# The last norm of three chains through ScalarE, with a new order of calls on every engine

**Profile.** The page is one execution under the profiler, slowest core; times in us unless marked ns, Lnnn a source line. Parts: engine busy times, 40 slices in busy tenths (PEclk is TensorE's granted clock), DMA queues, the critical chain, the costliest instruction groups (busy, mean ns, idle before and its releaser), DMA issues.

```text
span 154.4 us, 3312 instructions; the slowest of 8 cores (151.9 to 154.4 us)
## 1 busy us (share of the span) xinstructions
PE 140.6 (91%) x1218; PEld 130.7 (85%) x1218; DVE 99.3 (64%) x253; ACT 104.8 (68%) x246; POOL 86.3 (56%) x116
## 2 busy tenths in 40 slices
PE   5998999969999999999999999999999999998500
PEld 5997889667899799999999999999999999997200
DVE  6369999896986231945912551623994857684893
ACT  3175996896668699984766758698674488777300
POOL 7506349966596969897299098003530200358960
PEclk9999999999999999999999999999999999999965
DMA  5899602020003770000000000000000000000224
GB/s 96 216 322 331 130 0 70 21 54 0 0 22 78 246 240 36 0 4 0 0 0 4 0 0 4 0 2 0 6 0 0 0 4 0 0 0 4 68 68 136
DMA packets 3999, 8.35 MB, mean 54 GB/s; under 512 B 656, under 2 KB 2448, under 8 KB 3600
## 3 DMA queue, kind: packets, MB, share of 16 engines
q1 hardware_dynamic: 3984, 8.14, 18.5%
HBM read 6.30 MB, written 1.05 MB: 48 GB/s over the span
## 4 chain that ended last, share of the span: by engine, by line
PE 88%; DVE 7%; issue 2%; ACT 1%; POOL 0%; DVEq 0%; POOLq 0%; ACTq 0%
PE bank L339 40%; PE bank L343 19%; PE bank L458 5%; PE bank L351 5%; PE bank L570 4%; PE bank L370 4%; PE bank L482 3%; PE bank L469 2%; PE bank L552 2%; DVE res L1381 2%; DVE st L1213 1%; PE bank L561 1%; DVE res L1369 1%; DVE res L1388 1%; ACT scratch L742 1%
## 5 line engine op out<-in xcount | busy, mean ns | idle before, releaser
L1025 POOL TENSOR_SCALAR rstd<-mv 128x2 f32<-128x2 f32 x16 | 5.8, 362 | 34.5 <-DVE mv L1222 34.2
L1068 POOL TENSOR_TENSOR hT_lo<-scratch,hT_hi 128x512 fp32r<-128x512 f32 x8 | 10.7, 1340 | 16.7 <-ACT hT_hi L832 16.7
L339 PE MATMUL bank<-xT_hi,w_hi 128*128 128x256 f32 x64 | 17.5, 295 | 0.0
L339 PE MATMUL bank<-xT_hi,w_lo 128*128 128x256 f32 x64 | 16.7, 283 | 0.0
L1228 DVE TENSOR_TENSOR xT_lo<-bank,xT_hi 128x512 fp32r<-128x512 f32 x12 | 8.2, 686 | 12.7 <-ACT xT_hi L812 7.0
L339 PE MATMUL bank<-w_hi,hT_hi 128*128 128x256 f32 x64 | 16.0, 289 | 0.0
L826 ACT ACTIVATE scratch<-bank,cols 128x256 f32<-128x256 f32 x32 | 13.3, 468 | 3.5 <-PE bank L343 2.0
L339 PE MATMUL bank<-w_lo,hT_hi 128*128 128x256 f32 x64 | 15.7, 283 | 0.0
L343 PE MATMUL bank<-xT_lo,w_hi 128*128 128x256 f32 x64 | 13.0, 284 | 0.0
L1213 DVE BATCH_NORM_STATS2 st<-res 128x6 f32<-128x256 f32 x32 | 12.0, 417 | 0.7 <-DMA res<-x 0.4
L339 PEld LDWEIGHTS bank<-w_hi,hT_hi 128*128 128x128 f32 x64 | 12.2, 191 | 0.1
(11 more groups left out here) (125 smaller groups left out, 457.6 us busy)
## 6 DMA issues: line engine op xcount, KB each, us to landing
res<-x SPq DMA_DIRECT2D x4, 256.0 KB, 6.6
raw_b<-w SPq DMA_DIRECT2D x1, 1024.0 KB, 10.1
raw_a<-w SPq DMA_DIRECT2D x1, 1024.0 KB, 6.8
raw_b<-w_net SPq DMA_DIRECT2D x1, 1024.0 KB, 5.9
out<-res SPq DMA_DIRECT2D x8, 128.0 KB, 1.8
rows<-row_vectors SPq DMA_DIRECT2D x1, 768.0 KB, 12.8
kT<-scratch SPq DMA_DIRECT2D x12, 64.0 KB, 2.1
raw_a<-wvo SPq DMA_DIRECT2D x1, 512.0 KB, 7.1
```

The lines of the kernel that those rows point to most:

```text
L339: mm(dst, lhs(t, a), rhs(t, b), start=(n == 0 and b + a == 0), stop=False)
L1068: nc.gpsimd.tensor_tensor(h[1], hf[g][:, k % 2], h[0].bitcast(F32), ALU.subtract)\
```

**Timings so far.**

| what | value |
|---|---|
| time, median of 3 runs | 155.23 us (154.97 to 155.65) |
| profiled execution: its own time, and the span of its slowest core | 156.31 us, 154.4 us |
| TensorE busy | 140.6 us, 91% of the span |
| ScalarE, VectorE, GpSimd busy | 104.8, 99.3, 86.3 us |
| chain that ended last: TensorE, VectorE, issue | 88%, 7%, 2% |
| `bn_stats` of one tile on VectorE (L1213) | 417 ns |
| ScalarE pass over 128x256 from a bank (L826) | 468 ns |

**Reference program.**

```python
x = _L0_gnn_ref(x, adj, ...)      # attention and MLP, D = 256, F = 1024
for k in range(2):
    q = x @ Wq[k].T + bq[k]
    kk = x @ Wk[k].T + bk[k]
    attn = softmax(where(mask, -1e10, q @ kk.T / sqrt(128)))
    ctx = where(mask, 0, attn) @ x @ Wc[k].T
    m = mean(x + ctx); v = var(x + ctx)
    x = (x + ctx - m) * rsqrt(v + 1e-5) * ln_g[k] + ln_b[k]
```

**Modification.** Chains 0, 1 and 2 of the last norm are now normalised by ScalarE as `res * rstd + shift`, where GpSimd makes the root and `shift = -mean * root`. The gain and bias rows of chains 0 and 1 stay on GpSimd and those of chain 2 are on VectorE. Chain 3 keeps its way. The lists of calls have a new order throughout; only their ends, and the move of one load, are shown.

The new passes:

```diff
+            def l_hat_pass(g):
+
+                act.wait_ge(l_shift[g], 1)
+                for t in range(TILES):
+                    nc.scalar.activation(res[:, g, t], res[:, g, t], ACT.Identity, bias=shift[:, g, t:t + 1],
+                                         scale=rstd[:, g, t:t + 1]).then_inc(l_hat[g], 1)
...
-            def l_norm(g, l):
-
-                root(g, f"l{l}", centred=True)
-                pool.wait_ge(rstd_ready[g], 2 * NORM[f"l{l}"])
+            def l_shifted_root(g):
+
+                root(g, "l1", centred=True)
+                pool.wait_ge(rstd_ready[g], 2 * NORM["l1"])
 
                 nc.gpsimd.tensor_tensor(spare_p[:], minus_half[:, 0:1], minus_half[:, 0:1], ALU.add)
-                for t in range(TILES):
-                    last = nc.gpsimd.tensor_scalar(res[:, g, t], res[:, g, t], neg_mean[:, g, t:t + 1],
-                                                   rstd[:, g, t:t + 1], ALU.add, ALU.mult)
-                last.then_inc(l_normed[g], 1)
-                for row, op, done, by in ((lg_row[l], ALU.mult, l_normed, 1), (lb_row[l], ALU.add, l_x, TILES)):
-                    pool_normed[g] += 1
-                    pool.wait_ge(l_normed[g], pool_normed[g])
-                    nc.gpsimd.tensor_tensor(res[:, g], res[:, g], row.rearrange("p (t d) -> p t d", t=1)
-                                            .to_broadcast([P, TILES, D]), op).then_inc(done[g], by)
+                nc.gpsimd.tensor_tensor(shift[:, g], neg_mean[:, g], rstd[:, g], ALU.mult).then_inc(l_shift[g], 1)
+
+            def l_rows(g):
+
+                pool.wait_ge(l_hat[g], TILES)
+                nc.gpsimd.tensor_tensor(res[:, g], res[:, g], wide(lg_row[1]), ALU.mult).then_inc(l_normed[g], 1)
+                pool.wait_ge(l_normed[g], 1)
+                nc.gpsimd.tensor_tensor(res[:, g], res[:, g], wide(lb_row[1]), ALU.add).then_inc(l_x[g], TILES)
...
+            def l_rows(g):
+
+                for t in range(TILES):
+                    dve.wait_ge(l_hat[g], t + 1)
+                    tt(res[:, g, t], res[:, g, t], lg_row[1], ALU.mult).then_inc(l_normed[g], 1)
+                for t in range(TILES):
+                    dve.wait_ge(l_normed[g], t + 1)
+                    tt(res[:, g, t], res[:, g, t], lb_row[1], ALU.add).then_inc(l_x[g], 1)

```

The loads (SyncE):

```diff
 
+            load_2()
             move_k(1)
             move_k(2)
             move_k(3)
-            load_2()
             load_l()
```

The end of the list of TensorE:

```diff
+            l_turn_p(1, 1)
             l_mix(3, 0)
-            l_qk(1, 1)
-            l_xw(1, 1)
+            l_qk(2, 1)
+            l_xw(2, 1)
             l_turn_p(0, 1)
-            l_scores(1, 1)
-            l_qk(2, 1)
+            l_scores(2, 1)
             l_mix(0, 1)
-            l_xw(2, 1)
-            l_turn_p(1, 1)
             l_turn(3, 1)
-            l_scores(2, 1)
             l_mix(1, 1)
+            l_turn_p(2, 1)
             l_qk(3, 1)
             l_xw(3, 1)
             l_scores(3, 1)
-            l_turn_p(2, 1)
             l_mix(2, 1)
             l_turn_p(3, 1)
             l_mix(3, 1)
```

Of ScalarE:

```diff
+            l_copy_p(0, 1)
             l_copy_xw(2, 1)
             l_exps(2, 1)
+            l_hi(3, 1)
+            l_copy_p(2, 1)
             l_copy_qk(3, 1)
+            l_hat_pass(0)
             l_copy_xw(3, 1)
-            l_copy_p(2, 1)
             l_exps(3, 1)
             l_copy_p(3, 1)
+            l_hat_pass(1)
+            l_hat_pass(2)
```

Of GpSimd:

```diff
-            l_norm(0, 1)
-            l_norm(1, 1)
-            l_root(2, 1)
+            l_shifted_root(0)
+            l_shifted_root(1)
+            l_rows(0)
+            l_shifted_root(2)
+            l_rows(1)
             l_root(3, 1)
```

Of VectorE:

```diff
             norm_join(1)
+            l_front(3, 1)
             l_total(2, 1)
-            l_front(3, 1)
             l_residual(2, 1)
             l_stats(2, 1)
+            norm_join(2)
             l_total(3, 1)
-            norm_join(2)
-            l_centre(2, 1)
             l_residual(3, 1)
             l_stats(3, 1)
             norm_join(3)
-            l_scale(2, 1)
+            l_rows(2)
             l_centre(3, 1)
             l_scale(3, 1)
```

More of the change, by code:

```diff
@@ L160, in gnn_kernel @@
         rstd = sb("rstd", [P, CHAINS, TILES])
+        shift = sb("shift", [P, CHAINS, TILES])
         top = sb("top", [P, CHAINS, TILES, H])
@@ L202, in gnn_kernel @@
         l_normed = chain_sems("l_normed")
+        l_shift = chain_sems("l_shift")
+        l_hat = chain_sems("l_hat")
         l_x = chain_sems("l_x")
@@ L248, in heads, with wide @@
             return a.rearrange("p (h k) -> p h k", h=H)
+        def wide(row):
+            return row.rearrange("p (t d) -> p t d", t=1).to_broadcast([P, TILES, D])
         def spread(a):
@@ L598, in _ @@
             a_out(0)
+            a_scores(2, 1)
             a_turn_p(1, 0)
             a_turn_p(1, 1)
-            a_scores(2, 1)
+            a_qk(3, 0)
             a_values(1)
-            a_qk(3, 0)
             a_qk(3, 1)
@@ L609, in _ @@
             m_up(0, 0)
-            m_up(0, 1)
             a_scores(3, 0)
             a_scores(3, 1)
+            m_up(0, 1)
             m_turn(1)
@@ L615, in _ @@
             m_up(0, 3)
+            m_up(1, 0)
             a_turn_p(2, 1)
-            m_up(1, 0)
             m_up(1, 1)
@@ L620, in _ @@
             m_up(1, 2)
+            m_up(1, 3)
+            m_down(0, 0)
             a_out(2)
-            m_down(0, 0)
-            m_up(1, 3)
             m_down(0, 1)
             m_down(1, 0)
+            l_turn(0, 0)
+            m_down(1, 1)
             m_turn(2)
+            l_qk(0, 0)
+            l_turn(1, 0)
+            l_xw(0, 0)
             a_turn_p(3, 0)
-            m_down(1, 1)
+            l_qk(1, 0)
             m_up(2, 0)
             m_up(2, 1)
-            l_turn(1, 0)
             a_turn_p(3, 1)
-            l_turn(0, 0)
             m_up(2, 2)
+            m_up(2, 3)
             a_values(3)
[L636 to L641, removed]
             l_xw(1, 0)
             l_scores(1, 0)
+            a_out(3)
+            l_scores(0, 0)
             m_down(2, 0)
+            l_turn_p(1, 0)
+            m_down(2, 1)
             m_turn(3)
-            m_down(2, 1)
-            l_turn_p(1, 0)
+            l_turn_p(0, 0)
+            l_mix(1, 0)
+            l_mix(0, 0)
+            l_turn(2, 0)
             m_up(3, 0)
-            l_turn(2, 0)
             m_up(3, 1)
             m_up(3, 2)
-            l_turn_p(0, 0)
-            l_mix(1, 0)
             m_up(3, 3)
-            l_mix(0, 0)
             l_qk(2, 0)
             l_xw(2, 0)
+            l_turn(1, 1)
             l_scores(2, 0)
@@ L660, in _ @@
             m_down(3, 1)
-            l_turn(0, 1)
-            l_turn(1, 1)
+            l_qk(1, 1)
             l_turn_p(2, 0)
             l_turn(3, 0)
+            l_xw(1, 1)
+            l_scores(1, 1)
             l_mix(2, 0)
+            l_turn(0, 1)
             l_qk(3, 0)
@@ L873, in _ @@
             split_q(0)
+            a_full(0)
             split_q(1)
-            a_full(0)
             split_w(1)
@@ L882, in _ @@
             a_hi(1)
+            a_full(2)
+            a_hi(2)
             a_v(0)
+            a_q(1)
+            a_k_flat(1)
             split_1(0)
[L885 to L888, removed]
             a_v(1)
@@ L894, in _ @@
             a_full(3)
+            a_hi(3)
             a_copy_p(0, 0)
@@ L900, in _ @@
             a_hi_o(0)
-            a_hi(3)
             a_v(2)
             split_1(2)
+            split_1(3)
+            split_2(0)
             a_copy_p(1, 0)
@@ L906, in _ @@
             a_exp(2, 0)
-            split_1(3)
             a_hi_o(1)
@@ L910, in _ @@
             a_k_flat(3)
+            split_2(1)
+            split_2(2)
             m_hi(0)
+            split_2(3)
+            a_v(3)
             a_exp(2, 1)
-            a_v(3)
             m_gelu(0, 0)
@@ L916, in _ @@
             m_hi(1)
[L917 to L920, removed]
+            m_gelu(0, 2)
+            split_l(0)
             a_copy_p(2, 0)
             a_copy_p(2, 1)
-            m_gelu(0, 2)
             m_gelu(1, 0)
+            m_gelu(1, 1)
+            m_gelu(0, 3)
             a_hi_o(2)
-            m_gelu(0, 3)
-            split_l(0)
             split_l(1)
             split_l(2)
-            m_gelu(1, 1)
             m_gelu(1, 2)
-            split_l(3)
             m_gelu(1, 3)
             a_exp(3, 0)
+            l_hi(0, 0)
+            m_hi(2)
+            l_hi(1, 0)
+            l_copy_qk(0, 0)
+            l_copy_xw(0, 0)
             a_copy_p(3, 0)
             a_exp(3, 1)
-            m_hi(2)
+            split_l(3)
             m_gelu(2, 0)
@@ L940, in _ @@
             a_copy_p(3, 1)
-            l_hi(0, 0)
-            l_hi(1, 0)
+            l_copy_qk(1, 0)
+            m_gelu(2, 2)
             a_hi_o(3)
-            m_gelu(2, 2)
             m_gelu(2, 3)
-            l_copy_qk(0, 0)
-            l_copy_xw(0, 0)
-            l_copy_qk(1, 0)
             l_copy_xw(1, 0)
             l_exps(1, 0)
```

(154 more changed lines are left out.)

1 line of the change is left out of this document (removed).

**After the run.** Change in run time: +1.3%.

The changed kernel takes 157.38 us (156.96 to 157.77), against 155.12 us for the kernel before in the same session: a ratio of 1.0133, 95% interval 1.0102 to 1.0164, so about 2.1 us slower by the ratio. A fourth run, in which one die ran at a lower clock throughout, is left out of these numbers. The profiled execution took 157.77 us, with a span of 156.0 us on its slowest core, core 3 (before: core 4).

What follows compares the result with a forecast made beforehand. TensorE was taken to set the pace until the tail. From 155.2 us, 0.8 us less for the new norm in the tail and 0.4 us less idle TensorE gave 154.0 us, range 151.8 to 155.7.

Steps and rivals of the forecast that it cites:

- gain of 0.8: Tail, new norm: 2.44 us off the path, less 0.1 and 1.5 us, about 0.8 us less.
- The new order can win only at the two ends. In between it moves work under a full TensorE.: Whole kernel: TensorE is busy for all 30.00 us from 40 to 70 us, so reordering wins only at the ends.
- Chain 2's transpose of probabilities moves ahead of chain 3's projections: Tail stretch, 136 to 145 us: some of TensorE's 1.59 us of idle should go, counted as 0.4 us.
- chain 3's residual can start about 0.1 us after its product: Tail: with chain 2's centring off VectorE, the residual follows its product by about 0.1 us, before 1.59 us.
- Chain 2's rows are four passes of about 0.37 us, 1.5 us in all: Tail, VectorE: chain 2's rows now come behind chain 3's statistics, four passes over 256 elements, 1.5 us in all.
- The hold: Tail, VectorE: chain 2's centring, 2.24 us beside GpSimd's row passes where sisters need about 0.86, holds chain 3's residual.
- ScalarE's passes should hide.: ScalarE: the new norm's passes should hide, as its copies for chain 3 come first except for chain 0's.
- Early loading of the second weight should win nothing.: Second weight's load, moved early: wins nothing, as TensorE is full where the weight is used.
- The strongest way to a slower kernel: Tail: GpSimd's chain 1 rows stretch VectorE's by 1.4 us, root as late again: 156.8 us; chance of slower 0.18.

**Why the prediction was wrong.**

The main cause of the measured outcome is the new order of the calls, which the prediction had set down as worth nothing or a small gain. The forecast was 154.0 us, 1.2 less than before; the kernel became 2.1 us slower (157.38 us, ratio 1.0133, 1.0102 to 1.0164). With the new norm put into the old order it took 155.46 us, ratio 1.0027, so about 1.6 of the 2.1 us are the order; the norm itself costs the remaining 0.4, and no gain of 0.8 came from it.

Point by point:

- "The new order can win only at the two ends. In between it moves work under a full TensorE." This step failed, and it weighs most. It was read from a window in which TensorE is busy for all of 40 to 70 us, and taken to hold for all that lies between the ends. But an order can also lose, and it did in three places.
  - Up to chain 0's attention values, at 33 us, it lost about 0.5 us: 32.90 us before, and 33.35 in the mean of the six cores whose input was not late. With the first part of the lists of ScalarE, GpSimd and VectorE put back these values came at 32.84 us and the kernel took 156.67 us, a gain of 0.5 us by the ratios.
  - Right behind, it lost about 0.6 us more on cores not held by a transfer: from these values to chain 2's projection in layer 0 they took 76.2 us in the old order and 76.8 in the new. VectorE's rounding rest of chain 3 had been moved ahead of the rest of chain 0's output. It took 1.77 us beside a GpSimd pass, where it had taken 0.66, and TensorE waited 0.53 us for what stood behind it. This is read from the traces; no run put that call back alone.
  - From chain 2's projection in layer 0 to the last product it lost 0.9 us (34.90 to 35.81 on the five cores that kept their clock). With only the last part of the lists put back it was 34.91 us and the kernel took 156.54 us, a gain of 0.6 us, as the tail grew by 0.5. In the timeline chain 1's second layer was pulled ahead of chain 3's first, chain 3's product of layer 0 started 4.0 us later on the cores compared, and the 2.5 us that chain 3's rows used to lie ready ahead of their transpose became a wait of 0.27 us. What follows on chain 3 is one step waiting for the other.
  - The three make 2.0 us. In the tail 0.4 of that comes back: with the last product later, GpSimd's rows reach less far into VectorE's than with the new norm in the old order (8.36 us in the mean of seven cores, against 8.82 of eight).

- Chain 2's transpose of probabilities moves ahead of chain 3's projections, so some of the 1.59 us of idle TensorE there should go, counted as 0.4 us. This failed too. That transpose and chain 2's product had been filling waits which chain 3's four exponentials impose anyway. With the transpose moved ahead, the last transpose waits 1.47 us in one piece. With it moved back, and chain 3's rounding moved ahead of chain 2's exponentials, the last product came 0.26 us earlier on cores at full clock, and the kernel stayed at 157.25 us.

- In the tail, chain 3's residual can start about 0.1 us after its product. Right: it started 0.04 us after it, where it had started 1.59 us after it.

- Chain 2's rows are four passes of about 0.37 us, 1.5 us in all, and the tail is 0.8 us shorter. This term was mis-sized. (Half of the 0.68 us that it started from is 0.34, not 0.37.) In the changed kernel the first two took 1.68 us and the last two 0.75, since GpSimd's rows for chain 1 ran at the same time. Free of them a pass takes 0.39 to 0.43 us, and the four 1.4. The hold was thus not removed but moved, from chain 2's centring to chain 2's gain: from the end of the last product to VectorE's last pass it is 6.04 us on core 3 now and was 6.06 on core 4 before. In the old order the new norm even made the tail, from the last product to the end, 0.4 us longer (8.44 to 8.82 us). Without chain 1's two row passes on GpSimd, which leaves out a part of the work, it was 7.53 us. The saving forecast, 0.8 us, is about what that last run's tail shows against the kernel before, 8.44 - 7.53 = 0.9 us: the sum fits a GpSimd that is out of the way, which the change does not give. Its time was 154.42 us, 0.4 under the kernel before by the ratio. The Trainium skill ("SBUF — State Buffer", Who interferes with whom) states that a VectorE instruction with two SBUF inputs contends with a GpSimd instruction that reads SBUF, and calls their shared port pair an exclusive lock. The traces agree: a pass with two operands in SBUF took 1.48 us beside GpSimd's and 0.41 us without, and the residual, with one operand from a bank, took 0.88 us for two beside GpSimd's rows too.

- "ScalarE's passes should hide." Right: the first exponential of chain 3 started 0.03 us after the end of its maxima (143.69 to 143.72 us), with ScalarE's pass for chain 0 already done.

- "Early loading of the second weight should win nothing." Right as far as the runs show: with the load left early and the rest of the first part put back, chain 0's values came at 32.84 us, as before. No run moved the load alone.

- The strongest way to a slower kernel was named as GpSimd's rows stretching VectorE's, and the root coming late as well. The rows did stretch, and that cost the saving. But the two delays ran side by side: chain 3's root was done at 151.77 us, and VectorE's last row pass at 151.88. The figure given for this case, 156.8 us, lies near the measured 157.38 by accident, as the loss came from the order.

Left open: which of the reordered first lists costs the early 0.5 us. With ScalarE's first list alone put back the kernel stayed at 157.06 us, since VectorE then waited 1.06 us for ScalarE at a call that its own new list has earlier. The intervals of the partial runs overlap by a little with that of the changed kernel; the split between the three places rests on the traces.

**What to carry to other kernels.**

A busy engine in a window does not mean that the order of its work is free: ask which chain is last, and how long its data lie ready before each of its steps, 2.5 us at one step here. A reordering that spends that slack shows nothing in the busy shares and the whole loss at the end; comparing when equal amounts of work are done finds it. Compare core by core: a late input on two cores and a held transfer on five hid or swelled losses of half a microsecond in the means here. When a pass on VectorE with two operands in SBUF is on the path, look at what GpSimd does in the same microsecond before counting it at its undisturbed price: here passes of 0.41 and 0.66 us became 1.48 and 1.77.

**What the runs showed of the hardware.**

A small transfer inside the core took longer while instructions were fetched. Chain 2's keys are moved by four transfers of 64 KB, and chain 0's values are followed by a product that needs them. For these transfers in the kernel before, core 1 and core 4 show

```profile
DMA to landing us min/median/max: 2.0/2.2/2.4
```

and

```profile
DMA to landing us min/median/max: 2.0/3.2/4.1
```

On core 4 a packet of 16 KB of kind instruction began at 30.9 us and took 2.53 us, the last transfer of keys was issued at 30.9 and landed at 35.0; on core 1 the last was issued at 29.6 and landed at 31.7 and the fetch began at 31.6. On the five cores of this execution where that fetch began at 30.0 to 31.3 us, the last transfer took 3.1 to 4.1 us; on the three where it began at 31.6 us or later, 2.0 to 2.1. Which of the two holds the other is not shown. TensorE's wait there was 1.5 us on core 4 and none on core 1. It moves from run to run and core to core, in both kernels, and is the main reason why the time from chain 0's values to chain 2's projection in layer 0 scatters from 76.2 to 77.9 us in the kernel before.

Which of VectorE and GpSimd was held went by which began first in two traces. VectorE's subtraction of two 128x512 operands in SBUF took 1.77 us on core 0 of the changed kernel with the first part of its lists put back, where GpSimd's subtraction had begun 0.24 us ahead of it. On core 3 of the changed kernel with ScalarE's first list alone put back VectorE began 0.06 us ahead; its pass took 0.68 us, and GpSimd's 1.76 in place of 1.46.

The idle time ahead of the last product was followed by a lower clock on some cores, and not on others with the same wait. On core 7 of the changed kernel the windows ahead of and over the last product, and that product, are

```profile
142.00:143.50 1.50, 0.65 (x3) 0.22 (x2) 1.13 (x4) 1.30 (x7) 1.41 (x3) 1.00 0.00 0
144.90:147.20 2.30, 2.05 (x4) 1.18 (x4) 0.04 (x1) 1.83 (x5) 2.14 (x6) 0.50 0.34 114
```

```profile
145.08 2.05 PE L576 MATMUL bank<-scratch 128*128 128x256 f32 x4 [0.52 <-ACT scratch L882]
```

The granted clock was 1.00 (2.4 GHz) and then 0.50 (1.2 GHz), after the wait for the exponentials, and the product took 2.05 us. On core 3, which had waited as long, it took 1.10; on cores 4 and 5 1.36 and 1.57. Here the later product also let GpSimd's rows finish first: chain 2's gain passes took 0.73 us for two, and core 7's tail, from the last product to the end, was 7.39 us against 8.23 to 8.50 on the other cores.
